# Two conditional attention blocks on 8 cores: matmuls in column tiles, gains moved from the weights to x, output weights' low halves made by GpSimd

## The chip, the cores and the metric

One Trainium2 chip, all 8 of its cores, each on 4 of the 32 batch items, with no traffic between cores. The metric is the device time of the slowest core in microseconds, and the time of a kernel is the median over its runs.

## What is computed

The reference adds two attention blocks to x (32 items of 128 rows by 512 features, float32), one after the other:

```python
x = x + block0(x, attn_bias=fside, mask=bk0)       # scale 1/8, given bias
x = x + block1(x, mask=bf1)                        # l2-normed q and k, bias from a small net
...
xn = layernorm(x) * g_in
q, k, v = xn @ Wq (16 heads of 64), xn @ Wkv       # one key/value head for all 16
sim = q @ [null_k; k].T + bias, causal and key mask
out = softmax(sim) @ [null_v; v]
return layernorm(out @ Wo) * g_out                 # Wo is 1024 x 512
```

Block 1 also divides each query row of each head by its norm, and its bias comes from a two-layer network over relative positions. The inputs are float32, and the kernel keeps float32 accuracy: the large products (projections, output) are three matmuls of type fp32r each (high by high, high by low, low by high), the small ones (scores, values, transposes) are plain float32.

## The kernel before, in words

A core has N = 8 items in all: 4 for layer 0 and the same 4 for layer 1. Items go in pairs for the projections (`project_queries(s, g, r)`, four groups g of four heads, halves r) and one by one after that. For an item and group: `scores(n, g)`, VectorE's `add(n, g)` (bias and row maximum), ScalarE's `exps(n, g)`, VectorE's `sums`, GpSimd's `normalise`, TensorE's `transpose_p`, ScalarE's `copy_p`; for each half of the heads `attend(n, half)` multiplies with v, ScalarE and VectorE split the result into high and low (`split_o`), and `output(n, c)`, 8 chunks of 3 matmuls of 512 columns, sums into bank_y.

There is no loop that orders this. Each engine has its own list of calls, written out by hand, and semaphores tie them together. Every list is served strictly in order: SP's DMA queue, GpSimd, ScalarE, VectorE, TensorE.

The places that the change touches:

- `weights(layer, g)`: ScalarE (L682) writes the high parts, raw weight times g_in, in 4 instructions of 256 columns; VectorE (L980) the low parts. `split_x(n)` (L701, L1068) is one instruction on each.
- `output_lows(layer, c)` (L1043), VectorE: low half of the output weights, 16 instructions of 512 columns. `wo_raw` holds all 8 chunks of a layer, loaded by `load_wo` (L368).
- `attend` (L1392 through the helper `product`): three matmuls with all 128 output partitions. v is stored once with its columns in the lower half and zeros in the upper (k=0), once the other way (k=1), so that two products sum into the same place, and a third (k=2) serves the early queries.
- `query_norms(s, g)` (L1471), layer 1 only: per group 4 matmuls with the squared queries as weights and 2 columns moving, 8 such calls; `clamp_query_norms` on VectorE (L1078) and `query_norms` on GpSimd (L544, power -1/2, 8 columns) follow per group.
- `net_positions` (L1405), the first product of the bias network: 2 rows deep, 512 columns.
- `x_deviation` (L526, L528) and `y_deviation` (L534, L536): GpSimd adds the epsilon and takes the power.
- The last item uses the same `output`, `y_stats` (L1169), `y_center` (L1178), `y_finish` (L1187) as the others, and one store (L412).
- `idle(times)` (L1400): transposes without use that keep TensorE at work while the first x arrives.

Why the second and third product of `attend` are two:

```python
cols = slice(k * P, (k + 1) * P)
return [(v[:, row_of(n), k, :], pt[:, gs, cols].rearrange("p g (r i) -> p g r i", r=2))]
...
product(o[:, :, :, 0, :], passes(2))
product(o[:, :, :, 1, :], passes(0) + passes(1)).then_inc(pv_psum[half], 1)
```

Of the kernel before, what the change touches and what calls it, by code (L numbers as in the profile page):

```python
# [29 lines left out]
H = 16  # L30
# [16 lines left out]
TABLE_WIDTH = P + HALF  # L47
BLOCKS = [(0, LOW), (LOW, LOWS), (LOWS, LOWS + UP), (LOWS + UP, GW)]
# [47 lines left out]
def chunks_split(layer, g):  # L96

    return KC * (len(SPLIT_ORDER) * layer + SPLIT_ORDER.index(g))
# [12 lines left out]
def build(nc, x, bias0, columns, rows, masks, wq, wkv, wo, g_out, net_in, w1, b1, w2, out):  # L111
# [3 lines left out]
    with ExitStack() as ctx:  # L115
# [18 lines left out]
        wo_raw = sb("wo_raw", [P, OC, D])  # L134
# [24 lines left out]
        head_ones = sb("head_ones", [P, 2])  # L159
        minus_half = sb("minus_half", [P, 8])  # L160
# [10 lines left out]
        y_moments_sb = sb("y_moments_sb", [P, 6])  # L171
# [9 lines left out]
        q_squares = sb("q_squares", [P, 2, 2, P])  # L181
        net_e = q_squares[:, :, :, :].rearrange("p a u t -> p (a u) t")
# [3 lines left out]
        k_squares = sb("k_squares", [P, 2, DH])  # L186
# [46 lines left out]

        def wo_chunk(layer, c):
# [18 lines left out]
        def bank_of_y(n):  # L253

            return bank_q[0] if n == N - 1 else bank_y
# [31 lines left out]
        w_ready = sem("w_ready")  # L287
        wo_h_ready = sem("wo_h_ready")
# [13 lines left out]
        q_norm_psum = sem("q_norm_psum")  # L302
        q_clamp = sem("q_clamp")
# [26 lines left out]
        wo_half = sems("wo_half", 2)  # L330
        y_moments = sem("y_moments")
# [16 lines left out]
        def group_index(s, g):  # L348

            return (s - PAIRS // LAYERS) * G + g  # L350

# [4 lines left out]
        def _(sp):  # L356
# [8 lines left out]
            def load_wo(layer):  # L365
                for half in range(2):
                    chunks = slice(half * OC // 2, (half + 1) * OC // 2)
                    sp.dma_start(wo_raw[:, chunks, :], wo[layer, half].rearrange("p (c n) -> p c n", c=OC // 2))\  # L368
                        .then_inc(wo_loaded[layer][half], 16)
# [44 lines left out]
            load_x(0)  # L414
            load_columns()
# [16 lines left out]
            load_wo(0)  # L432
            load_g_out(0)

            sp.wait_ge(w_ready, chunks_split(1, SPLIT_ORDER[0]))
            load_wkv(1)
            for g in range(G):
                load_wq(1, g)
# [9 lines left out]

            sp.wait_ge(wo_ready, OC)
            load_wo(1)  # L450
            for n in range(B, N):
                store(n)

            sp.wait_ge(x_stored, 16 * B)
# [1407 lines left out]
```

## Time and profile before

| what | us |
|---|---|
| median of 3 runs (188.05 to 188.63) | 188.44 |
| the profiled execution, its own time | 187.25 |
| its span, first to last instruction, slowest core | 185.4 |
| spans of the 8 cores | 183.5 to 185.4 |
| TensorE busy | 177.0 (95%) |
| VectorE busy | 131.1 (71%) |
| ScalarE busy | 119.4 (64%) |
| GpSimd busy | 104.4 (56%) |

All rows are those of the slowest core. PE is the matmul side of TensorE and PEld its weight loads, DVE is VectorE, ACT ScalarE, POOL GpSimd, SP the engine that issues most DMAs. Matmul ends are modelled, so the time that a step takes of TensorE is read from one start to the next. A plain float32 matmul stands as two records (x2), an fp32r matmul and a transpose as one.

### The profile page before, as it was taken

How to read it: one execution, taken by the hardware profiler on the slowest of the kernel's cores; microseconds unless marked ns; L12 is line 12 of the kernel's file. 1: busy time of each engine (PE TensorE's matmuls, PEld its weight loads, DVE VectorE, ACT ScalarE, POOL GpSimd, SP SyncE). 2: the span in 40 equal slices, each digit the busy share in tenths (PEclk: the TensorE clock that was granted, in tenths of full speed). 3: DMA queues.
4: the chain of work that ended last, by engine and by line, in shares of the span. 5: the costliest groups of instructions: out<-in, count | busy, mean ns of one | idle time of the engine just before them, and what ended most of it. 6: DMA issues, size and time to landing. Idle time of an engine off the chain costs nothing.

```text
span 185.4 us, 3831 instructions; the slowest of 8 cores (183.5 to 185.4 us)
## 1 busy us (share of the span) xinstructions
PE 177.0 (95%) x1108; PEld 157.2 (85%) x1108; DVE 131.1 (71%) x464; ACT 119.4 (64%) x414; POOL 104.4 (56%) x194
## 2 busy tenths in 40 slices
PE   6699999999999999999999999999999999999980
PEld 6569998699998888888998899999998888888860
DVE  4776758869428696699749598949697399475354
ACT  3471948687998568664984445796788566776200
POOL 1309077888166469723063379857897977564101
PEclk9958999999999999999999999999999999999997
DMA  4999999800004746860000000000000000100111
GB/s 136 249 308 349 321 328 343 284 15 0 0 4 53 94 75 133 214 244 0 0 5 0 0 2 4 0 2 4 0 2 4 2 0 0 41 16 4 57 57 57
DMA packets 7847, 15.77 MB, mean 85 GB/s; under 512 B 1938, under 2 KB 4370, under 8 KB 7188
## 3 DMA queue, kind: packets, MB, share of 16 engines
q1 hardware_dynamic: 7684, 15.28, 28.8%
q10 hardware_dynamic: 144, 0.26, 0.4%
q8 instruction: 9, 0.15, 0.3%
q14 instruction: 10, 0.08, 0.1%
HBM read 13.70 MB, written 1.84 MB: 84 GB/s over the span
## 4 chain that ended last, share of the span: by engine, by line
PE 93%; DMA 2%; DVE 2%; POOL 1%; POOLq 0%; issue 0%
PE bank_q L1392 25%; PE bank_y L1555 21%; PE bank_s L1512 12%; PE bank_o L1392 11%; PE bank_p L1521 6%; PE bank_t L1392 4%; PE bank_q L1471 3%; PE bank_q L1555 3%; PE bank_y L1392 2%; DMA x_all<-in_x 2%; PE bank_t L1438 2%; PE bank_o L1405 1%; PE bank_p L1400 1%; PE bank_y L1438 1%; PE bank_t L1490 0%; DVE x_all L1187 0%
## 5 line engine op out<-in xcount | busy, mean ns | idle before, releaser
L756 ACT ACTIVATE p_raw<-s_sb,neg_m 128x66 f32<-128x66 f32 (+1 forms) x128 | 46.4, 369 | 7.7 <-DVE neg_m L1149 4.2
L1392 PE MATMUL bank_q<-xt_h,wq_h 128*128 128x256 f32 x128 | 37.8, 295 | 0.0
L517 POOL TENSOR_TENSOR p_sb<-p_raw,rden 128x256 f32<-128x256 f32 x32 | 21.9, 684 | 27.2 <-DVE rden L1156 22.9
L1392 PE MATMUL bank_q<-xt_l,wq_h 128*128 128x256 f32 x128 | 36.2, 282 | 0.0
L1392 PE MATMUL bank_q<-xt_h,wq_l 128*128 128x256 f32 x128 | 36.1, 282 | 0.0
L508 POOL TENSOR_TENSOR bias_g<-bias,mask_row 128x260 f32<-128x260 f32 x32 | 22.5, 704 | 12.3 <-issue 5.4
L1512 PE MATMUL bank_s<-kt,qt 128*128 128x132 f32 (+1 forms) x128 | 26.6, 331 | 0.0
L1555 PE MATMUL bank_y<-wo_h,ot_h 128*128 128x512 f32 x56 | 25.3, 452 | 0.0
L1512 PEld LDWEIGHTS bank_s<-kt,qt 128*128 128x128 f32 x128 | 22.6, 189 | 3.2 <-issue 0.4
L764 ACT ACTIVATE pt<-bank_p 128x384 f32<-128x384 f32 x32 | 15.6, 486 | 15.0 <-PE bank_p L1521 14.9
L1392 PEld LDWEIGHTS bank_q<-xt_h,wq_h 128*128 128x128 f32 x128 | 24.5, 192 | 0.3 <-DVE xt_l L1068 0.2
L1392 PEld LDWEIGHTS bank_q<-xt_l,wq_h 128*128 128x128 f32 x128 | 24.6, 192 | 0.1
L756 ACT ACTIVATION_READ_ACCUMULATOR p_raw<-s_sb,neg_m 128x1 f32 x128 | 24.6, 192 | 0.0
L1392 PEld LDWEIGHTS bank_q<-xt_h,wq_l 128*128 128x128 f32 x128 | 24.4, 191 | 0.0
L1392 PE MATMUL bank_o<-pt,v 128*128 128x256 f32 x96 | 23.5, 381 | 0.0
L1555 PE MATMUL bank_y<-wo_h,ot_l 128*128 128x512 f32 x56 | 22.1, 395 | 0.0
L1555 PE MATMUL bank_y<-wo_l,ot_h 128*128 128x512 f32 x56 | 22.1, 395 | 0.0
L1392 PEld LDWEIGHTS bank_o<-pt,v 128*128 128x128 f32 x96 | 17.4, 190 | 2.1
L682 ACT ACTIVATE wq_h<-raw,cols_sb 128x256 fp32r<-128x256 f32 (+1 forms) x40 | 16.2, 482 | 4.6 <-DMA raw<-in_wkv 4.3
L980 DVE SCALAR_TENSOR_TENSOR wq_l<-raw,cols_sb,wq_h 128x256 fp32r<-128x256 f32 (+1 forms) x40 | 15.9, 462 | 2.6 <-ACT wq_h L682 2.5
L1143 DVE SCALAR_TENSOR_TENSOR s_sb<-bank_s,q_rnorm,bias_g 128x130 f32<-128x130 f32 (+1 forms) x64 | 15.9, 311 | 2.3 <-POOL bias_g L509 1.5
L1140 DVE CUSTOM_DVE_ANT_0 s_sb<-bank_s,bias_g 128x130 f32<-128x130 f32 (+1 forms) x64 | 12.7, 253 | 5.7 <-POOL bias_g L509 2.7
(125 smaller groups left out, 367.9 us busy)
## 6 DMA issues: line engine op xcount, KB each, us to landing
raw<-in_wq SPq DMA_DIRECT2D x8, 512.0 KB, 10.6
wo_raw<-in_wo SPq DMA_DIRECT2D x4, 1024.0 KB, 12.9
w_sb<-in_w SPq DMA_DIRECT2D x1, 1024.0 KB, 13.4
out_x<-x_all SPq DMA_DIRECT2D x4, 256.0 KB, 2.0
bias<-in_bias SPq DMA_DIRECT2D x1, 784.0 KB, 10.4
x_all<-in_x SPq DMA_DIRECT2D x3, 256.0 KB, 13.4
bias_table<-net SPq DMA_DIRECT2D x1, 768.0 KB, 10.3
raw<-in_wkv SPq DMA_DIRECT2D x2, 256.0 KB, 6.5
```

The costliest lines, as they stand in the source:

```text
L508: pool.tensor_tensor(low_blocks(to), low_blocks(of), row.unsqueeze(1).broadcast_to([P, 2, LOW]), ALU.add)
L517: pool.tensor_tensor(to[:, 0:2 * P].rearrange("p (e j) -> p e j", e=2), low_blocks(of)[:, :, 2:LOW], r[:, 0:2, :].broadcast_to([P, 2, P]), ...
L682: act.activation(wq_h[:, c, cols], raw_group(g)[:, c, :], ACT.Copy, scale=g_in_sb[:, layer, c:c + 1])\
L756: last = act.activation(p_raw[:, g % 2, lo:hi], s_sb[:, g % 2, lo:hi], ACT.Exp, bias=neg_m[:, h:h + 1], scale=-1.0 if layer_of(n) == 0 els ...
L764: act.activation(pt[:, g, :], bank_p[:, 0:PW], ACT.Copy).then_inc(pt_ready[g], 1)
L980: dve.scalar_tensor_tensor(out=wq_l[:, c, cols], in0=raw_group(g)[:, c, :], scalar=g_in_sb[:, layer, c:c + 1], in1=wq_h[:, c, cols].bitcas ...
L1140: last = dve.tensor_tensor_reduce(out=to, in0=of, in1=b, scale=-1.0, scalar=MOST, op0=ALU.add, op1=ALU.min, accum_out=neg_m[:, h:h + 1])
L1143: last = dve.scalar_tensor_tensor(out=to, in0=of, scalar=q_rnorm[:, slot_of(n), h:h + 1], in1=b, op0=ALU.mult, op1=ALU.add)
L1392: last = pe.matmul(to, a, b, start=(k == 0), stop=(k == len(passes) - 1))
L1512: last = pe.matmul(to, qt[:, k, g, u, :], kt[:, k, :, 0:seen], start=True, stop=True)
L1521: last = pe.transpose(bank_p[:, cols], p_sb[:, g % 2, cols], ident[:, :])
L1555: last = pe.matmul(bank_of_y(n)[:, :], a[:, c, :], b, start=(c == 0 and k == 0), stop=(c == OC - 1 and k == 2))
```

## The change

Stated part by part, and then the core of the diff:

1. `attend`: the second and third product become two matmuls that write 64 output partitions each (column tiles), neither summing onto the other.
2. `query_norms(s)`: once per pair rather than per group. Four matmuls with a 32-column weight (`head_ones`) and 512 squared-query columns moving, each to its own 32 output partitions; ScalarE copies the sums out, 4 transposes bring them back, VectorE clamps in 4 instructions, and GpSimd takes the power in 2 instructions of 16 columns. The norms of an item are ready for all heads at once.
3. g_in is applied to x, not to the weights: `weights` is one instruction per group on each engine (two for the first group), `split_x` four on each. The first key weights' low half is GpSimd's.
4. `output_lows` goes from VectorE to GpSimd. `wo_raw` has half its size, so the second half of a layer is loaded only when the low parts of the first are made, and that wait stands in SP's queue ahead of what follows there.
5. The last item's output is made in two halves of 256 columns, in two banks, and finished and stored by halves.
6. The epsilon add goes to VectorE; x[1] is loaded by SP's queue, not ScalarE's; `net_positions` stands behind the first projections; `idle` is 24, 4 and 10 instead of 20, 4 and 6.
7. Every engine's list is ordered anew.

```diff
-        wo_raw = sb("wo_raw", [P, OC, D])
+        wo_raw = sb("wo_raw", [P, OC // 2, D])
...
+            def load_wo(layer, half):
+                if layer + half > 0:
+                    sp.wait_ge(wo_ready, OC * layer + half * OC // 2)
+                sp.dma_start(wo_raw[:, :, :], wo[layer, half].rearrange("p (c n) -> p c n", c=OC // 2))\
+                    .then_inc(wo_loaded[layer][half], 16)
...
             load_wkv(1)
+            load_wo(0, 1)
             for g in range(G):
                 load_wq(1, g)
...
+            def query_norms(s, a):
+
+                pool.wait_ge(q_clamp, 2 * (s - 2) + a + 1)
+                pool.wait_ge(s_ready[3], 2 * s)
+                pool.tensor_tensor(q_rnorm[:, a, :], q_clamped[:, a, :], minus_half[:, :], ALU.pow).then_inc(q_rnorm_ready, 1)
...
+            def output_lows(layer, first):
+
+
+                pool.wait_ge(wo_h_ready, (OC * layer + first) // 2 + 1)
+                for c in range(first, first + 2):
+                    hi, lo = wo_chunk(layer, c)
+                    pool.tensor_tensor(lo, wo_raw[:, c % (OC // 2), :], hi.bitcast(F32), ALU.subtract).then_inc(wo_ready, 1)
...
-                for c in range(KC):
-                    act.activation(wq_h[:, c, cols], raw_group(g)[:, c, :], ACT.Copy, scale=g_in_sb[:, layer, c:c + 1])\
-                        .then_inc(w_h_ready, 1)
+                for cols, raw_cols in parts_of(layer, g):
+                    act.activation(wq_h[:, :, cols], raw_group(g)[:, :, raw_cols], ACT.Copy).then_inc(w_h_ready, 1)
...
+                for c in range(KC):
+                    act.activation(xt_h[:, c, cols], bank_of_x(n)[:, c * P:(c + 1) * P], ACT.Copy,
+                                   scale=g_in_sb[:, layer_of(n), c:c + 1]).then_inc(xt_h_ready, 1)
...
+            def copy_query_norms(s):
+
+                act.wait_ge(q_norm_psum, s - 1)
+                act.activation(q_sums, bank_q[0][:, :].rearrange("p (a u t) -> p a u t", a=2, u=2), ACT.Copy)\
+                    .then_inc(q_sums_copied, 1)
...
-                    dve.wait_ge(q_rnorm_ready, group_index(pair_of(n), g) + 1)
+                    dve.wait_ge(q_rnorm_ready, n - B + 1)
...
+                for g in range(G):
+                    last = pe.matmul(bank_q[0][g * QUADRANT:(g + 1) * QUADRANT, :], head_ones[:, :],
+                                     q_squares[:, g, :, :, :].rearrange("p a u t -> p (a u t)"), start=True, stop=True)
                 last.then_inc(q_norm_psum, 1)
...
-                product(o[:, :, :, 0, :], passes(2))
-                product(o[:, :, :, 1, :], passes(0) + passes(1)).then_inc(pv_psum[half], 1)
+                up = pt[:, gs, 2 * P:PW].rearrange("p g (r i) -> p g r i", r=2)
+                pe.matmul(o[:, :, :, 0, :], v[:, row_of(n), 2, :], up, start=True, stop=True)
+                for e in range(2):
+                    r, cols = slice(e * DH, (e + 1) * DH), slice(e * P, (e + 1) * P)
+                    p = pt[:, gs, cols].rearrange("p g (r i) -> p g r i", r=2)
+                    last = pe.matmul(o[r, :, :, 1, :], v[:, row_of(n), e, r], p, start=True, stop=True)
+                last.then_inc(pv_psum[half], 1)
...
+            def output_last(c, h):
...
+                for k, (a, b) in enumerate(((ot_h, hi), (ot_h, lo), (ot_l, hi))):
+                    last = pe.matmul(last_y(h), a[:, c, :], b[:, feature_half(h)], start=(c == 0 and k == 0),
+                                     stop=(c == OC - 1 and k == 2))
```

The new order of TensorE's list where the norms of the first pair of layer 1 are made:

```diff
+            attend(3, 0)
+            transpose_p(3, 2)
+            query_norms(2)
             transpose_p(3, 3)
+            scores(4, 0)
             output(3, 0)
+            transpose_query_norms(2)
+            scores(4, 1)
             attend(3, 1)
             output(3, 1)
             output(3, 2)
             output(3, 3)
+            scores(4, 2)
+            scores(4, 3)
```

## Rows read from the trace of the kernel before

**Rows 1.** Page: busy time, and 40 slices of the span in tenths.

```profile
PE 177.0 (95%) x1108; PEld 157.2 (85%) x1108; DVE 131.1 (71%) x464; ACT 119.4 (64%) x414; POOL 104.4 (56%) x194
...
PE   6699999999999999999999999999999999999980
```

**Rows 2.** Chain that ended last, in order of time: start, us, engine, line, count.

```profile
9.61 2.00 PE bank_o L1405 x2
...
31.74 3.43 PE bank_y L1392 x8
...
46.14 1.29 PE bank_o L1392 x6
...
48.20 2.87 PE bank_q L1392 x24
...
62.77 2.10 PE bank_y L1555 x9
...
96.57 0.79 PE bank_q L1471 x8
```

**Rows 3.** Groups of PE by line and form: busy, mean ns, idle before.

```profile
L1392 PE MATMUL bank_o<-pt,v 128*128 128x256 f32 x96 | 23.5, 381 | 0.0
...
L1471 PE MATMUL bank_q<-head_ones,q_squares 128*128 128x2 f32 x64 | 7.7, 242 | 0.0
```

**Rows 4.** Timeline around the network's 16-column product: start, us, instruction, idle before it.

```profile
54.44 0.49 PE L1521 MATMUL bank_p<-ident,p_sb 128*128 128x128 f32 x3
54.86 0.77 PEld L1392 LDWEIGHTS bank_y<-y_t,w_sb 128*16 128x16 f32 x8 [0.17 <-issue]
...
55.84 0.74 PEld L1512 LDWEIGHTS bank_s<-kt,qt 128*128 128x128 f32 x4 [0.21 <-issue]
...
56.52 0.36 PE L1392 MATMUL bank_q<-xt_h,wq_h 128*128 128x256 f32 x1
...
95.38 0.49 PE L1521 MATMUL bank_p<-ident,p_sb 128*128 128x128 f32 x3
...
95.63 0.47 PE L1555 MATMUL bank_y<-wo_h,ot_h 128*128 128x512 f32 x1
```

**Rows 5.** Groups by line and form on ACT, DVE and POOL.

```profile
L709 ACT ACTIVATE qt<-bank_q 128x512 f32<-128x512 f32 x16 | 9.5, 596 | 9.0 <-PE bank_q L1392 9.0
...
L1143 DVE SCALAR_TENSOR_TENSOR s_sb<-bank_s,q_rnorm,bias_g 128x130 f32<-128x130 f32 x32 | 9.7, 347 | 2.3 <-POOL bias_g L509 1.5 <-PE bank_s L1512 0.8
L1143 DVE SCALAR_TENSOR_TENSOR s_sb<-bank_s,q_rnorm,bias_g 128x66 f32<-128x66 f32 x32 | 7.5, 276 | 0.0
...
L1078 DVE TENSOR_SCALAR q_clamped<-bank_q 128x8 f32<-128x8 f32 x8 | 1.3, 159 | 1.1 <-PE bank_q L1471 1.1
...
L517 POOL TENSOR_TENSOR p_sb<-p_raw,rden 128x256 f32<-128x256 f32 x32 | 21.9, 684 | 27.2 <-DVE rden L1156 22.9 <-PE bank_p L1521 4.2
...
L544 POOL TENSOR_TENSOR q_rnorm<-q_clamped,minus_half 128x8 f32<-128x8 f32 x8 | 14.3, 1789 | 3.5 <-DVE q_clamped L1078 3.5
L519 POOL TENSOR_TENSOR p_sb<-p_raw,rden 128x128 f32<-128x128 f32 x32 | 14.1, 440 | 0.0
L528 POOL TENSOR_TENSOR x_rstd<-x_var_eps,minus_half 128x1 f32<-128x1 f32 x8 | 4.9, 608 | 0.7
```

**Rows 6.** Busy time by stretch: PE, PEld, DVE, ACT, POOL, then PEclk, DMA share, GB/s.

```profile
109.00:139.00 30.00, 30.00 (x239) 29.23 (x237) 24.16 (x82) 22.85 (x83) 25.27 (x37) 1.00 0.01 2
```

**Rows 7.** Timeline of the start: weights' parts, x's last split, first projection.

```profile
6.95 1.28 ACT L682 ACTIVATE wq_h<-raw,cols_sb 128x128 fp32r<-128x128 f32 x4 [4.29 <-DMA raw<-in_wkv]
...
8.50 1.14 DVE L980 SCALAR_TENSOR_TENSOR wq_l<-raw,cols_sb,wq_h 128x128 fp32r<-128x128 f32 x4
...
11.35 0.69 DVE L1068 TENSOR_TENSOR xt_l<-bank_y,xt_h 128x512 fp32r<-128x512 f32 x1 [1.11 <-ACT xt_h L701]
```

**Rows 8.** Timeline of the end, behind the last matmul.

```profile
179.82 0.40 PE L1555 MATMUL bank_q<-wo_h,ot_l 128*128 128x512 f32 x1
180.25 0.70 DVE L1169 BATCH_NORM_STATS2 y_moments_sb<-bank_q 128x6 f32<-128x512 f32 x1 [1.92 <-PE bank_q L1555]
...
181.56 0.57 POOL L536 TENSOR_TENSOR y_rstd<-y_var_eps,minus_half 128x1 f32<-128x1 f32 x1
182.16 0.75 DVE L1187 SCALAR_TENSOR_TENSOR x_all<-y_t,y_rstd,x_all 128x512 f32<-128x512 f32 x1 [0.21 <-POOL y_rstd L536]
```

More of the change, by code:

```diff
@@ L93, in layer_of_pair, with halves_of, queries_split, parts_split @@
     return layer_of(2 * s)
-def chunks_split(layer, g):
-    return KC * (len(SPLIT_ORDER) * layer + SPLIT_ORDER.index(g))
+def halves_of(layer, g):
+    return 2 if (layer, g) == (0, 0) else 1
+def queries_split(layer, g, parts):
+    return parts_split(layer, g, parts) - layer - 1
+def parts_split(layer, g, parts):
+    earlier = [(l, h) for l in range(layer + 1) for h in SPLIT_ORDER if l < layer or SPLIT_ORDER.index(h) < SPLIT_ORDER.index(g)]
+    return sum(halves_of(l, h) for l, h in earlier) + min(parts, halves_of(layer, g))
 def wait(e, sem, value):
@@ L232, in raw_group, with parts_of @@
             return part.rearrange("p (c n) -> p c n", c=KC)
+        def parts_of(layer, g):
+            cols = group_columns(g)
+            step = (cols.stop - cols.start) // halves_of(layer, g)
+            return [(slice(at, at + step), slice(at - cols.start, at - cols.start + step))
+                    for at in range(cols.start, cols.stop, step)]
         def wo_chunk(layer, c):
@@ L1554, in output @@
                 for k, (a, b) in enumerate(((ot_h, hi), (ot_h, lo), (ot_l, hi))):
-                    last = pe.matmul(bank_of_y(n)[:, :], a[:, c, :], b, start=(c == 0 and k == 0),
+                    last = pe.matmul(bank_y[:, :], a[:, c, :], b, start=(c == 0 and k == 0),
                                      stop=(c == OC - 1 and k == 2))
@@ L1629, in _ @@
             output(1, 0)
             output(1, 1)
-            transpose_p(2, 2)
             output(1, 2)
+            scores(3, 0)
             output(1, 3)
-            scores(3, 2)
             output(1, 4)
-            attend(2, 0)
-            transpose_p(2, 3)
+            transpose_p(2, 1)
             output(1, 5)
@@ L1681, in _ @@
-            project_queries(2, 3, 1)
-            query_norms(2, 2)
-            scores(4, 1)
-            scores(4, 2)
-            transpose_x(7)
-            query_norms(2, 3)
-            transpose_p(4, 0)
-            scores(4, 3)
+            transpose_p(4, 1)
+            transpose_x(6)
+            attend(4, 0)
+            scores(5, 0)
+            scores(5, 1)
+            transpose_p(4, 2)
+            output(4, 0)
+            output(4, 1)
+            transpose_x(7)
+            transpose_p(4, 3)
@@ L1689, in _ @@
+            output(4, 2)
+            scores(5, 2)
+            attend(4, 1)
+            project_queries(3, 0, 0)
+            project_queries(3, 0, 1)
             project_keys_values(3)
-            project_queries(3, 0, 0)
-            scores(5, 0)
+            project_queries(3, 1, 0)
             transpose_keys_values(3)
-            project_queries(3, 0, 1)
-            transpose_p(4, 1)
-            project_queries(3, 1, 0)
             project_queries(3, 1, 1)
-            query_norms(3, 0)
@@ L1710, in _ @@
+            output(4, 3)
+            query_norms(3)
+            transpose_p(5, 1)
+            output(4, 4)
             scores(6, 0)
-            transpose_p(5, 0)
-            attend(4, 1)
-            output(4, 0)
+            transpose_query_norms(3)
+            attend(5, 0)
+            transpose_p(5, 2)
             scores(6, 1)
-            output(4, 1)
-            transpose_p(5, 1)
-            output(4, 2)
-            project_queries(3, 3, 1)
-            output(4, 3)
-            output(4, 4)
```

817 lines of the change are left out of this document (421 added, 396 removed).

## The prediction

> **What bounds the kernel now.** I read the page first. TensorE is busy for 95% of the span and for 9 tenths or more of every slice but the first two and the last two, while VectorE, ScalarE and GpSimd have a quarter to almost half of the span free [rows 1]. Then the chain of waits, piece by piece: between the first projection and the last output it is a list of TensorE's own steps, one behind the other, whose lengths are their column counts [rows 2]. Twelve fp32r matmuls of 256 columns take 2.87/2 = 1.43 us (0.12 each), three of 512 columns 0.70 (0.23 each), a plain float32 product of 256 columns 1.29/3 = 0.43, one of 512 columns 3.43/4 = 0.86. No other engine's wait stands among them. So the time is the sum of TensorE's work plus a start and an end, and whatever the change takes off VectorE or ScalarE is worth nothing by itself: TensorE covers it. What counts is (a) TensorE's work and (b) waits of TensorE that the new orders open.
>
> **What the change does to TensorE's work.**
>
> Attend. 16 calls with three float32 products of 256 columns, six records, 1.29 us a call [rows 2, 3]. One product stays whole, the other two become 64 columns of weights each. If they run side by side in two tiles, 0.43 is saved per call, 6.9 us in all. If one runs behind the other, nothing is. No row of before has two tiles at once, so these are the ends. Against the saving stands a price for the change of the array's layout. The nearest row is the network's last product, 16 output columns wide, between full-width work [rows 4]. The three transposes ahead of it last 0.42 from their start to its start, where the same three last 0.25 at 95.38. Its eight records last 55.84 - 54.86 = 0.98, where eight half products of 128 columns are 8 x 0.107 = 0.86. The scores behind last 0.68 against 2 x 260 and 2 x 132 columns, about 0.66. And weight loads, which otherwise run ahead of the matmul in front, start late on both sides (0.17 and 0.21 of idle). Together 0.3 us for one excursion. I take 0.3 with side-by-side tiles: 16 x (0.43 - 0.3) = 2.1 us saved. The Trainium skill (TensorEngine Tiling (Array Packing), Key Properties) says that changing the tiling mode drains TensorE; the 0.17 and 0.21 agree with that, and without such a drain the sum would have 4.8 us more of gain here.
>
> Query norms. 8 calls at 0.79 = 6.3 us now, bound by weight loads for 2 columns of work [rows 2, 3]. After: two calls of four float32 products of 512 columns. Side by side one such call is 0.86, one behind the other 3.4. Each is followed by 4 transposes (0.11 each, 0.4 a call) and costs an excursion (0.3). So 2 x (0.86 + 0.4 + 0.3) = 3.1, a saving of 3.2; at the other end 2 x 4.1 = 8.2, a loss of 1.9. I take the same end as for attend.
>
> Net positions. It cost 2.0 us at 9.61, in a stretch in which TensorE waited for x anyway [rows 2]. Now it stands between the first two halves of the projections. It is one float32 product of 512 columns, 0.86 at full clock, and it is 2 rows deep, another layout: 0.86 + 0.3 = 1.2 us lost. If the clock is still at its lower level there, the two records cost 2.0 as before and the loss is 2.3.
>
> Last item. 24 matmuls at 0.23 become 48 at 0.12: 5.6 against 5.8, +0.1. The end gets shorter. Now it is 185.4 - 179.8 = 5.6 us [rows 8]: stats 0.70, aggregate, power on GpSimd, finish 0.75, store. Statistics and finish by halves take off about 0.3 before the first store; center and finish of the second half follow, so the last store leaves about 0.1 to 0.2 later than half of all that, and it is half as large. I take -0.4, between 0 and -1.
>
> Start. The first projection waits for the split of x[1]. That was one instruction of 0.69 on VectorE [rows 7]; now it is four on ScalarE and four on VectorE. The nearest rows, four weight pieces of 128 columns, take 1.28 and 1.14. But ScalarE no longer puts 1.7 us of weights between the two splits. My count ends at 12.2 where it ended at 12.0. I take 0, between -0.5 and +1.
>
> Weights, output lows, epsilon: no TensorE work. GpSimd gets 16 subtractions of 512 columns. From 684 ns for 256 columns and 440 for 128 [rows 5], 1.9 ns a column, one is 1.2 us and all are 19 us, plus 1.2 for the first key weights. GpSimd goes from 104 to about 119 us busy, and VectorE loses 11 us of lows. Queued behind a pair of lows (2.4 us) is `normalise`, and TensorE's transpose_p waits for that. In the thickest stretch GpSimd is 25.3 us busy of 30 [rows 6]; the lows of the second layer's last chunks fall just behind it. The covers elsewhere are several output chunks long.
>
> The half buffer. SP holds load_wo(0, 1), the second layer's query weights and the table store behind four lows. Those I place at about 50 us, the table not before 55, the weights are used from 60 on: covered, at nothing. If the lows came 8 us later, every microsecond more would reach weights(1, 0).
>
> **New waits.** The norms of a pair now come in one batch. Behind transpose_query_norms(2) TensorE has one call of scores (0.65), attend (1.3) and three outputs (2.1), 4.1 us, before scores(4, 2), which needs add(4, 0). The chain until then: clamps 4 x 0.16, the power of 16 columns, four adds (2 x 0.35 + 2 x 0.28 = 1.25). The power costs 608 ns for one column and about 1.65 to 1.79 us for eight [rows 5], so 16 are about 3.1. Sum 5.0 and 0.3 of hand-offs: 1.2 us late. Scores(4, 3) directly behind needs add(4, 1), 2 us on, with 0.65 of cover. That is 2.5 us at worst; the second pair has more cover and perhaps 0.3. Before, groups came one by one and hid this. I take 2.0 for all new waits, between 0 and 6.
>
> **The sum.** -2.1 - 3.2 + 1.2 + 0.1 - 0.4 + 0 + 2.0 = -2.4 us. The profiled execution took 187.25 (span 185.4 and 1.85 around it), so it would be 184.8. The median of the runs is 1.2 above that execution, and taking the difference over gives 188.44 - 2.4 = 186.0.
>
> **Rivals.**
> - Tiles side by side and no layout price where tiles follow a full product. For: in the row that I took the price from, the neighbours are a transpose and scores, not a like product. Against: the late weight loads stand on both sides of it. 19 excursions x 0.3 = 5.7 us less: 180.3. Chance 0.18.
> - Staggered tiles: each product is two records, and the second record of one tile must pass before the first of the next tile is issued. Then only neighbours overlap: three steps of 0.215 instead of two in attend (+0.215 x 16 = 3.4), five of 0.43 instead of two in the norms (+2.6). 192.0, slower. It decides when TensorE issues strictly in order; every row here has starts in order, so nothing speaks against it but that no tiles were there to see. Chance 0.14. 
> - No overlap at all, the change does not do what it says: +6.9 and +5.1, 198.0. Chance 0.04.
> - Waits eat the gain: the batch of norms and GpSimd's longer queue cost 6 us, not 2. For: GpSimd at 25.3 of 30 us [rows 6], a 3.1 us power ahead of every first add. Against: VectorE and ScalarE are relieved. It decides above 4.5 us. 190.0. Chance 0.12, and 0.08 for a sum that comes out near nothing.
> - The forecast, 184.5 to 187.5: 0.44.
>
> **How the numbers follow.** About 0.3% (0.6 us) is what a measurement of this kernel can tell from no change. Faster: forecast and first rival, 0.62. Same: 0.08. Slower: 0.14 + 0.04 + 0.12 = 0.30. The range takes in most of the first rival and of the staggered case: 180.0 to 192.0; serial tiles and the outer parts of both are left out. Since cases of both signs hold weight, the forecast's own range is 184.5 to 187.5.
>
> **What would show it.** In the profile of the changed kernel: the start-to-start time of an attend call (1.29 now; 1.15 as forecast, 0.86 without a layout price, 1.37 staggered, 1.6 serial), and whether the two 64-wide products have nearly equal starts. A norms call of 0.9, 2.1 or 3.4. Idle of TensorE ahead of scores(4, 2) and scores(4, 3), with the add's output or the power as releaser. Idle ahead of transpose_p with GpSimd's normalise as releaser. Net positions near 16 us at 0.86 or 2.0. The forecast is wrong if attend takes as long as now, if TensorE's idle between 13 and 178 us exceeds 4 us, or if the weights' load shows up as a releaser near 60 us.

## The result, and the profile after

The changed kernel takes 1.0337 times the time of before (95% interval 1.0273 to 1.0401): 194.43, 195.66 and 193.88 us, of which 195.66 is the profiled execution, against 188.28. That is some 6 us slower; the forecast was 186.0 and its range ended at 192.0. Ratios leave disturbed executions out. Where a difference of ratios is given in us, it is multiplied by 188.4.

The page of the changed kernel, to be laid beside [rows 1]: span, busy time, and three of the lines in 40 slices of 4.85 us.

```profile
span 193.9 us, 3825 instructions; the slowest of 8 cores (189.7 to 193.9 us)
...
PE 175.9 (91%) x1100; PEld 144.6 (75%) x1100; DVE 122.7 (63%) x460; ACT 119.2 (62%) x411; POOL 121.8 (63%) x191
...
PE   6759999999999999999999973999999969899990
...
POOL 2316864949688977617497899542856868964111
PEclk9966999999999999999999999589999999999998
```

TensorE's busy time fell by 1.1 us, and what is left of the span rose from 185.4 - 177.0 = 8.4 to 193.9 - 175.9 = 18.0. The hole stands in the 24th and 25th slice (112 to 121 us, digits 7 and 3), where GpSimd's digit is 9, and the granted clock's is 5 and then 8 right behind it. Smaller holes are the 6 at 155 us and the 8 at 165.

The work itself came out much as forecast. The groups of TensorE's matmuls by form, against [rows 3]:

```profile
L1621 PE MATMUL bank_o<-pt,v 128*64 128x256 f32 x64 | 10.9, 421 | 0.0
L1617 PE MATMUL bank_o<-pt,v 128*128 128x256 f32 x32 | 10.2, 401 | 0.0
...
L1544 PE MATMUL bank_q<-raw,head_ones 128*32 128x512 f32 x16 | 2.1, 603 | 0.0
```

And the timeline of the net positions, of an attend and of a norms call (start, us, instruction), read from one start to the next:

```profile
17.41 1.36 PE L1478 MATMUL bank_o<-wo_raw 2*128 2x512 f32 x2
18.70 0.39 PE L1465 MATMUL bank_q<-xt_h,wq_h 128*128 128x256 f32 x1
...
102.15 0.59 PE L1617 MATMUL bank_o<-pt,v 128*128 128x256 f32 x2
102.67 0.65 PE L1621 MATMUL bank_o<-pt,v 128*64 128x256 f32 x4
103.26 0.55 PE L1602 MATMUL bank_p<-ident,p_sb 128*128 128x128 f32 x3
103.73 1.06 PE L1544 MATMUL bank_q<-raw,head_ones 128*32 128x512 f32 x8
104.73 0.55 PE L1602 MATMUL bank_p<-ident,p_sb 128*128 128x128 f32 x3
...
106.56 0.60 PE L1552 MATMUL bank_q<-ident,raw 128*128 128x128 f32 x4
106.99 0.72 PE L1593 MATMUL bank_s<-kt,qt 128*128 128x260 f32 x3
```

The net positions take 1.29 us, attend 0.52 + 0.59 = 1.11, the four products of a norms call take 1.00 together (1.21 in the second call, at 147.58), and its transposes 0.43.

What TensorE waited for (engine, line: us in total, times, longest), where before had only the two waits of the start:

```profile
PE bank_p L1602 <- POOL p_sb L549: 5.8, 4, 2.9
PE bank_t L1465 <- DVE xt_l L1123: 3.2, 1, 3.2
PE bank_p L1473 <- POOL minus_half L500: 1.5, 1, 1.5
PE bank_s L1593 <- DVE s_sb L1202: 1.3, 2, 0.7
PE bank_t L1511 <- DVE xn L1115: 0.5, 1, 0.5
PE bank_y L1637 <- DVE ot_l L1221: 0.3, 1, 0.3
```

`transpose_p` waits four times, 5.8 us, for the last piece of a `normalise`. GpSimd's timeline ahead of the longest of these shows why:

```profile
107.51 2.93 POOL L571 TENSOR_TENSOR q_rnorm<-q_clamped,minus_half 128x16 f32<-128x16 f32 x1 [1.11 <-DVE q_clamped L1136]
110.41 2.50 POOL L603 TENSOR_TENSOR wo_l<-wo_raw,wo_h 128x512 fp32r<-128x512 f32 x2
...
116.95 2.91 POOL L571 TENSOR_TENSOR q_rnorm<-q_clamped,minus_half 128x16 f32<-128x16 f32 x1
119.84 0.61 POOL L547 TENSOR_TENSOR p_sb<-p_raw,rden 128x256 f32<-128x256 f32 x1
120.41 0.40 POOL L549 TENSOR_TENSOR p_sb<-p_raw,rden 128x128 f32<-128x128 f32 x1
```

VectorE's side of the same piece, the reciprocal that `normalise(4, 1)` needs:

```profile
115.99 0.17 DVE L1215 RECIPROCAL rden<-esum 128x4 f32<-128x4 f32 x1
```

From 107.5 to 124 GpSimd is idle once. The reciprocal is there at 116.16, but the power of the pair's second item, for which nobody asks before item 5 is added, is one instruction of 2.91 us ahead of it in the queue. TensorE's timeline there:

```profile
111.72 0.90 PE L1593 MATMUL bank_s<-kt,qt 128*128 128x260 f32 x4 [0.60 <-DVE s_sb L1202]
113.28 0.90 PE L1593 MATMUL bank_s<-kt,qt 128*128 128x260 f32 x4 [0.66 <-DVE s_sb L1202]
...
117.54 0.40 PE L1637 MATMUL bank_y<-wo_h,ot_l 128*128 128x512 f32 x1
120.86 0.90 PE L1602 MATMUL bank_p<-ident,p_sb 128*128 128x128 f32 x3 [2.92 <-POOL p_sb L549]
121.56 1.06 PE L1511 MATMUL bank_t<-ident,xn 128*128 128x128 f32 x4
122.41 1.15 PE L1617 MATMUL bank_o<-pt,v 128*128 128x256 f32 x2
123.49 1.12 PE L1621 MATMUL bank_o<-pt,v 128*64 128x256 f32 x4
```

Behind the 2.92 us of idle time every step takes about twice as long: attend 1.08 + 1.06, where it was 0.52 + 0.59 at 102.15. That is the lower of the clock's two levels (1.2 GHz). The Trainium skill (TensorE: Matmul & The Clock Gate, Part 1) ties the granted clock to TensorE's recent activity; the fall behind the idle time agrees.

The idle time doesn't always bring the fall. All eight cores of this execution wait 2.9 us there. From the start of those transposes to the next ones it then takes 6.4 us on cores 0 and 3, 5.1 to 5.4 on cores 1, 2, 5 and 7, and 3.8 on cores 4 and 6, where the clock stayed up. The slowest core is one of those that pay in full, 2.6 us.

### The profile page after: what moved, and what is told of

Its sections match the earlier page's. It is cut to its first block, busy times and chain, and to the rows that moved or that the text cites. A ratio compares the mean times of both kernels' runs of the same rounds, so it can differ in the third digit from the quotient of the medians.

```text
span 193.9 us, 3825 instructions; the slowest of 8 cores (189.7 to 193.9 us)
## 1 busy us (share of the span) xinstructions
PE 175.9 (91%) x1100; PEld 144.6 (75%) x1100; DVE 122.7 (63%) x460; ACT 119.2 (62%) x411; POOL 121.8 (63%) x191
## 4 chain that ended last, share of the span: by engine, by line
PE 69%; POOL 9%; DVE 8%; issue 7%; DMA 3%; ACT 2%; SPq 1%; POOLq 1%; DVEq 0%; ACTq 0%
PE bank_q L1465 21%; PE bank_y L1637 16%; PE bank_s L1593 9%; PE bank_p L1602 5%; PE bank_t L1465 4%; PE bank_o L1621 4%; POOL q_rnorm L571 3%; PE bank_q L1650 3%; PE bank_o L1617 3%; DMA raw<-in_wkv 3%; PE bank_y L1465 2%; DVE s_sb L1202 2%; PE bank_t L1511 2%; POOL wo_l L603 1%; POOL p_sb L549 1%
## 5 line engine op out<-in xcount | busy, mean ns | idle before, releaser
L547 POOL TENSOR_TENSOR p_sb<-p_raw,rden 128x256 f32<-128x256 f32 x32 | 21.4, 667 | 26.7 <-DVE rden L1215 23.1
L1465 PE MATMUL bank_q<-xt_h,wq_l 128*128 128x256 f32 x128 | 36.6, 286 | 0.0
L1593 PE MATMUL bank_s<-kt,qt 128*128 128x132 f32 (+1 forms) x128 | 28.2, 349 | 1.3 <-DVE s_sb L1202 1.3
L1637 PE MATMUL bank_y<-wo_h,ot_h 128*128 128x512 f32 x56 | 24.6, 439 | 0.3 <-DVE ot_l L1221 0.3
L603 POOL TENSOR_TENSOR wo_l<-wo_raw,wo_h 128x512 fp32r<-128x512 f32 x16 | 22.7, 1448 | 0.0
L1602 PE MATMUL bank_p<-ident,p_sb 128*128 128x128 f32 x96 | 16.6, 282 | 5.9 <-POOL p_sb L549 5.8
L1602 PEld LDWEIGHTS bank_p<-ident,p_sb 128*128 128x128 f32 x96 | 11.6, 143 | 12.6 <-POOL p_sb L549 8.4
L1221 DVE SCALAR_TENSOR_TENSOR ot_l<-bank_o,cols_sb,ot_h 128x512 fp32r<-128x512 f32 x16 | 11.9, 742 | 7.2 <-ACT ot_h L827 7.0
```

The source lines that it names most:

```text
L547: pool.tensor_tensor(to[:, 0:2 * P].rearrange("p (e j) -> p e j", e=2), low_blocks(of)[:, :, 2:LOW], r[:, 0:2, :].broadcast_to([P, 2, P]), ...
L603: pool.tensor_tensor(lo, wo_raw[:, c % (OC // 2), :], hi.bitcast(F32), ALU.subtract).then_inc(wo_ready, 1)
L1221: dve.scalar_tensor_tensor(out=ot_l[:, cs, :], in0=bank_o[:, :].rearrange("p (c t) -> p c t", c=4), scalar=null_v_col, in1=ot_h[:, cs, :]. ...
L1465: last = pe.matmul(to, a, b, start=(k == 0), stop=(k == len(passes) - 1))
L1593: last = pe.matmul(to, qt[:, k, g, u, :], kt[:, k, :, 0:seen], start=True, stop=True)
L1602: last = pe.transpose(bank_p[:, cols], p_sb[:, g % 2, cols], ident[:, :])
```

## The experiments

The first block undoes one part of the change, the second does one part alone, the third builds up from before, the fourth undoes two.

**No powers.** `query_norms` on GpSimd multiplies; the norm division of the queries is left out.

```diff
- pool.tensor_tensor(q_rnorm[:, a, :], q_clamped[:, a, :], minus_half[:, :], ALU.pow)
+ pool.tensor_tensor(q_rnorm[:, a, :], q_clamped[:, a, :], minus_half[:, :], ALU.mult)
```

> The changed kernel with GpSimd's power of the query norms (4 instructions of 16 columns, 2.9 us each) replaced by a multiplication; the division by the norm is left out, and nothing else. Theory, GpSimd's queue with the 2.9 us powers ahead of the adds and ahead of normalise(4,1): TensorE's waits at scores(4,2), scores(4,3), transpose_p(4,1), scores(6,2), scores(6,3) and transpose_p(6,x) go, and with them the 3 us at the lower clock near 121 us: 8 to 12 us less than the changed kernel, 182 to 186 us. Rival, the output weights' low halves (16 x 1.4 us on GpSimd) are the cause: 1 to 3 us less, 191 to 193 us. Rival, TensorE's new tile work is itself slower in place: no difference beyond 1 us.

Measured: 185.19 us, ratio 0.9827 (0.977 to 0.9884). Against the changed kernel 0.051, or 9.6 us. What TensorE still waits for:

```profile
PE bank_t L1465 <- DVE xt_l L1123: 2.7, 1, 2.7
PE bank_p L1473 <- POOL minus_half L500: 1.5, 1, 1.5
PE bank_t L1511 <- DVE xt_l L1123: 0.5, 1, 0.5
```

All waits for `s_sb` and `p_sb` are gone. The four powers, 11.7 us on an engine that is 63% busy, are the whole loss and more. In the changed kernel's profile TensorE waits 5.8 + 1.3 + 0.3 = 7.4 us behind the start, of which 0.5 is left here, and the slowed steps above cost 2.6. That makes 9.5, against the 9.6 of the timed runs.

**Low halves back on VectorE**, the half buffer kept, each pair placed beside its use.

```diff
# GpSimd's list
- output_lows(l, c)
# VectorE's list: behind net_norm, net_silu, sums(2, 0), values_out(1), sums(3, 3), sums(4, 1), sums(5, 0), sums(5, 2)
+ output_lows(l, c)
```

> The changed kernel with the output weights' low halves back on VectorE, at like places in its list; half-size raw buffer, tiles and norms in one batch stay. Theory of the powers: 1 to 4 us less than the changed kernel (190 to 193 us), since normalise(4,0) and (4,1) start 2.5 us earlier but the powers stay. Rival, the low halves on GpSimd: 6 to 9 us less, 185 to 188 us.

Measured: 1.0416 (1.0351 to 1.048). Taking 19 us off GpSimd gains nothing, not even the 1 to 4 us expected; TensorE's wait for `p_sb` is 6.4 us in four, 3.6 the longest.

**The second power behind `normalise(4, 2)`.**

```diff
- query_norms(2, 1)
  normalise(4, 1)
...
  normalise(4, 2)
+ query_norms(2, 1)
```

> The changed kernel with one line of GpSimd's list moved: query_norms(2,1), 2.9 us, stands behind normalise(4,2) and no longer ahead of normalise(4,1). Theory, that one power makes TensorE wait 2.9 us at transpose_p(4,1) and then pay about 3 us at the lower clock: the wait and the clock loss go, 4 to 6 us less, 188 to 190 us. Rival, the GpSimd queue as a whole is behind there and the wait only moves to transpose_p(4,2) or scores(5,2): less than 2 us.

Measured: 1.0327 (1.0273 to 1.0382), no change. The wait has only moved. TensorE's waits in this kernel:

```profile
PE bank_t L1511 <- DVE xt_l L1123: 3.1, 1, 3.1
PE bank_p L1602 <- POOL p_sb L549: 2.8, 3, 1.2
```

So the rival holds. The power runs at 120.38 now, and what stands behind it there is `x_deviation(7)`, which VectorE needs for x[7] and, behind that in its own queue, for the split of x[6], on which `transpose_x(7)` waits.

**Powers of 8 columns**, one half ahead of a normalisation and one behind.

```diff
- query_norms(2, 1)
  normalise(4, 1)
+ query_norms(2, 1, 0)
...
  normalise(4, 2)
+ query_norms(2, 1, 1)
# likewise (2, 0), (3, 0) and (3, 1); output_lows(1, 6) goes behind (3, 0)
```

> The changed kernel with each power of 16 columns cut into two of 8 (1.65 us each by the rows of before, 13.2 us in all instead of 11.7), and group 0 and 1 of an item wait for the first half only; on GpSimd the halves stand one behind the other or one normalise apart. Theory, the length of one uninterrupted power ahead of adds and normalises makes the waits: 2 to 4 us less than the changed kernel, 190 to 192 us. Rival, the sum of GpSimd's work behind the batch is what TensorE waits for, however it is cut: no difference, or 0 to 1 us more.

Measured: 1.0362 (1.0317 to 1.0408), no gain. That is what the rival said: the sum of the work counts, however it is cut. But the edit isn't clean. The wait for `p_sb` fell to 2.6 us, and moving `output_lows(1, 6)` made a new one of 3.0 at an output, so the run can't tell the two apart.

**Norms by group**, eight powers of 8 columns, each as soon as its group is projected, the rest of the change kept.

```diff
- query_norms(s)  transpose_query_norms(s)  copy_query_norms(s)
+ query_norms(s, g)   # after each group's projection, as before
```

> The changed kernel with the query norms as before: per group, 16 calls less of column tiles, no copy and no transposes back, 8 powers of 8 columns placed as soon as each group is projected. TensorE's work for norms is 6.5 us again instead of 3.1, so 3.2 us more work. Theory, the batch of norms is what costs: its 10 us of waits and low clock go, 187 to 189 us, 5 to 7 us less than the changed kernel in spite of more TensorE work. Rival, the price of the powers alone, in any form: 195 us or more, since 13 us of powers are on GpSimd as well and TensorE has more to do.

Measured: 1.0364 (1.0308 to 1.0419), no gain, where the theory had 5 to 7 us. TensorE is 178.5 us busy of 193.9. The wait for `p_sb` is 1.1 us, but there are new ones of 1.7 in three for ScalarE's squares, ahead of the norms. Less idle time (15.4 for 18.0) is paid for with more work: the batch's saving is given back.

**A filler for the clock.** 24 useless transposes of the identity ahead of `transpose_p(4, 1)`.

```diff
  output(3, 7)
+ fill(24)
  transpose_p(4, 1)
```

> The changed kernel with 24 transposes without use (0.107 us each, 2.6 us) in front of transpose_p(4,1), where TensorE stands idle for 2.9 us and its granted clock then falls to the lower level for some 5 us. If that fall is worth what I read from the rows (steps there take twice their time, 3 us): 2 to 3 us less than the changed kernel, 191.5 to 192.5 us. If the clock falls anyway or another engine sets the pace there: no difference, within 1 us.

Measured: 1.0246 (1.016 to 1.0332), from two executions. The two ratios lie 1.7 us apart, but their intervals overlap, so the timed gain is not settled. The trace settles what the filler does. Core 4 (mean granted clock 0.999):

```profile
114.49 2.78 PE L1661 MATMUL bank_t<-ident 128*128 128x128 f32 x24
117.57 0.55 PE L1602 MATMUL bank_p<-ident,p_sb 128*128 128x128 f32 x3 [0.30 <-POOL p_sb L549]
...
121.35 0.49 PE L1602 MATMUL bank_p<-ident,p_sb 128*128 128x128 f32 x3
```

The stretch that took up to 6.4 us in the changed kernel takes 3.78 here, and the same on cores 0, 1, 5, 6 and 7 (cores 2 and 3 stood at 0.852 over the whole span and don't bear on it). So the fall comes from the idle time and costs a core up to 2.6 us, beside the wait itself.

**Parts done alone in the kernel of before.** Column tiles in `attend`:

```diff
- product(o[:, :, :, 0, :], passes(2))
- product(o[:, :, :, 1, :], passes(0) + passes(1)).then_inc(pv_psum[half], 1)
+ pe.matmul(o[:, :, :, 0, :], v[:, row_of(n), 2, :], up, start=True, stop=True)
+ for e in range(2):
+     last = pe.matmul(o[r, :, :, 1, :], v[:, row_of(n), e, r], p, start=True, stop=True)
+ last.then_inc(pv_psum[half], 1)
```

> The kernel before with one part of the change alone: attend's second and third product as two matmuls of 64 output columns in column tiles. If the tiles run side by side with a layout price as read in the changed kernel (a call of 1.10 to 1.15 us for 1.23 to 1.29), TensorE saves 16 x 0.13 to 0.19 us and nothing else binds: 2 to 3 us faster than before, 185.3 to 186.3 us. If other engines take up what TensorE gives: within 0.5 us of before. If tiles cost: slower.

Measured: 187.04 us, 0.9941 (0.991 to 0.9973), faster by 1.1 us (0.5 to 1.7), where 2 to 3 were expected. TensorE's busy time fell by 2.2 us, from 177.0 to 174.8. No version that leaves nothing out is faster. The last item in halves on top of it:

```diff
- output(7, c)
+ output_last(c, 0)
+ output_last(c, 1)
# and the statistics, finish and store by halves, as in the change
```

> The kernel before with two parts of the change: attend's column tiles and the last item in halves of 256 columns with two stores. If the end gets 0.4 us shorter as predicted: 0.3 to 0.6 us below the kernel with tiles alone, 186.5 us. If the second half's center, finish and store stand behind the first and eat it: that of tiles alone, 187.0 us, within 0.3.

Measured: 0.9959 (0.9935 to 0.9983): the halves of the last item are worth nothing that can be told. And before without powers (the norm division left out):

```diff
- ... minus_half ..., ALU.pow)
+ ... minus_half ..., ALU.mult)
```

> The kernel before with GpSimd's power of the query norms (8 instructions of 8 columns, 1.65 to 2.0 us each, 14.3 us in all) replaced by a multiplication; the division by the norm is left out. Theory, the powers cost only where a batch of norms stands in front of the adds: before they are covered wholly, and the time is that of before within 0.5 us. Rival, GpSimd's powers cost time in any order and the changed kernel only inherits it: 3 us or more below before.

Measured: 1.0006 (0.9981 to 1.0031). The powers of the norms (eight of 8 columns here, 14.3 us busy) are free in the kernel of before; the four of 16 columns cost 9.6 us in the changed one.

**Low halves on GpSimd, in the kernel of before**, full buffer, in pairs ahead of their use.

```diff
# VectorE's list
- output_lows(l, c)
# GpSimd's list: behind masked_bias(1, 3), normalise(1, 1), masked_bias(2, 1), normalise(1, 3),
# masked_bias(4, 0), query_norms(2, 3), normalise(4, 3), query_norms(3, 1)
+ output_lows(l, c)
```

> The kernel before with one part of the change alone: the 16 subtractions of the output weights' low halves on GpSimd in pairs, full-size raw buffer, lists otherwise untouched. 16 x 1.3 = 21 us more on GpSimd, 11 us less on VectorE. If covered: within 0.5 us of before. If transpose_p waits for a normalise behind a pair of lows: 1 to 4 us slower, with GpSimd's normalise as releaser.

Measured: 194.59 us, 1.0342 (1.0275 to 1.0408): 6.4 us lost by this part alone. GpSimd's timeline at the longest wait of TensorE:

```profile
140.26 2.51 POOL L569 TENSOR_TENSOR wo_l<-wo_raw,wo_h 128x512 fp32r<-128x512 f32 x2 [2.09 <-ACT wo_h L709]
...
145.39 0.40 POOL L519 TENSOR_TENSOR p_sb<-p_raw,rden 128x128 f32<-128x128 f32 x1
```

And TensorE's there:

```profile
145.85 0.55 PE L1513 MATMUL bank_p<-ident,p_sb 128*128 128x128 f32 x3 [2.37 <-POOL p_sb L519]
...
147.20 0.42 PE L1384 MATMUL bank_q<-xt_h,wq_h 128*128 128x256 f32 x1
147.42 0.42 PE L1384 MATMUL bank_q<-xt_l,wq_h 128*128 128x256 f32 x1
```

The queue held 2.09 us of waiting for ScalarE's high half, 2.51 of low halves and two bias additions ahead of the normalisation. Afterwards a projection matmul takes 0.21 rather than 0.12, from one start to the next.

**Everything but the new orders**: before's lists, norms by group and full buffer, with x scaled, the epsilon on VectorE, x[1] loaded by SP, tiles, last item in halves, and low halves on GpSimd.

```diff
+ attend, split_x, weights, last_* as in the change; output_lows on GpSimd as in the run above
# all lists in the order of before
```

> All parts of the change but three: the norms stand per group as before, the raw buffer has its full size, and every engine's list is in the order of before (low halves on GpSimd put near where VectorE had them). Attend's tiles, gains on x, the last item in halves, epsilon on VectorE, first key weights and all low halves on GpSimd stay. Compared with the norms by group in the new orders (1.036 of before). Theory, the new orders leave TensorE nothing to do while item 4 fills the softmax chain and while GpSimd takes powers: with before's orders the waits in the second layer go and the kernel is at 0.99 to 1.00 of before, 187 to 188.5 us. Rival, other parts (gains on x with its longer split, 21 us more of subtraction on GpSimd) make the waits: 1.02 or more, 192 us.

Measured: 197.97 us, 1.0518 (1.0429 to 1.0607), slower than the changed kernel. The theory that the new orders alone are the fault fell here; with the low halves on VectorE they do cost something, as the run with both costs of GpSimd undone shows.

**The same with the low halves on VectorE**, at before's places.

```diff
# GpSimd's list
- output_lows(l, c)
# VectorE's list, one chunk at a time, as before
+ output_lows(l, c)
```

> e9_orders_before with the output weights' low halves back on VectorE at the places of the kernel before (one at a time); so the kernel before with every other part of the change (x scaled, column tiles, split last item, first weights in one piece) but no new order, no batch of norms and no half buffer. Theory A (GpSimd's 20 us of low halves are what costs, as in e10_before_lows_pool, where they alone cost 6.4 us): the 9.6 us of e9_orders_before fall by 6 to 9, ratio 1.00 to 1.02. Theory B (the other parts cost about as much by themselves, through ScalarE's and VectorE's longer split of x ahead of the projections): ratio 1.03 to 1.05, with TensorE's waits for xt_l near e9_orders_before's 4.5 us.

Measured: 190.73 us, 1.012 (1.0098 to 1.0142). Theory A holds: low halves on GpSimd are 7.5 of the 9.8 us above. The other 2.3 us, 3.0 above the version with tiles and halves, belong to what is left between the two: x scaled, the weights' new pieces, the first key weights on GpSimd, the epsilon add and the load of x[1]. TensorE's waits in this kernel point at x's split:

```profile
PE bank_t L1473 <- DVE xt_l L1111: 3.9, 2, 3.3
PE bank_p L1481 <- POOL minus_half L503: 1.5, 1, 1.5
PE bank_t L1519 <- DVE xt_l L1111: 1.2, 2, 0.8
PE bank_q L1473 <- issue: 1.1, 1, 1.1
```

The 3.3 of the first line stand ahead of the first projection, which starts at 13.15 us, as it does in the version with tiles and halves (13.17). Behind the start there are 0.8, 0.3 and 0.6 us for `xt_l` and the 1.1 without a named releaser: 2.8 in all, where that version has none.

**Low halves on GpSimd without powers**, in the kernel of before (norm division left out).

```diff
# e10_before_lows_pool, and
- ... minus_half ..., ALU.pow)
+ ... minus_half ..., ALU.mult)
```

> e10_before_lows_pool with the power in query_norms replaced by a multiplication (leaves out the norm division of the queries). Theory A (GpSimd's queue is what is full: powers are free beside low halves on VectorE, and low halves would be free without powers): ratio 0.995 to 1.01. Theory B (each pair of low halves, 2.5 us in one piece, delays by itself a normalise or bias that TensorE's chain needs, powers or not): ratio 1.02 to 1.035, and the wait of about 2 us at the third item's output in layer 0, where there are no powers, stays in both cases.

Measured: 1.0276 (1.0251 to 1.0301). Theory B: what costs is a piece of 2.5 us (and its wait for ScalarE) ahead of a due normalisation. Without powers 1.2 us come back, less than the two intervals can tell from nothing, and the same wait of 2.4 us for `p_sb` is in this profile too. GpSimd was 57% busy.

**Both costs of GpSimd undone in the changed kernel**: norms by group and low halves on VectorE.

```diff
# e7_norms_by_group, and output_lows moved as in e2_lows_dve
```

> The changed kernel with both costs of GpSimd undone: norms by group as before (eight powers of 8 columns) and the low halves on VectorE, the half buffer, column tiles and own orders kept. Theory A (either load alone already fills GpSimd's queue where it is late, so undoing one gained nothing in e2_lows_dve and e7_norms_by_group): ratio 0.99 to 1.01. Theory B (in the changed kernel's order there is a further wait, on the split of x or the half buffer): 1.02 to 1.04.

Measured: 1.0327 (1.0304 to 1.035). That is theory B's range, but not for the waits it named. TensorE's longest wait behind the start is 0.8 us, and it is 177.8 us busy of 192.9: the long waits are gone, and so is the batch's saving of work; many small gaps stay.

**No powers and low halves on VectorE** (norm division left out).

```diff
# e1_no_power, and output_lows moved as in e2_lows_dve
```

> e1_no_power with the low halves on VectorE as well (leaves out the norm division of the queries). If GpSimd's low halves cost something of their own once the powers are gone, the ratio is below e1_no_power's 0.983, down to 0.96; if they are covered there, or VectorE loses as much, 0.98 to 0.99.

Measured: 0.9877 (0.9847 to 0.9907), the same as without powers alone or slightly worse. In the changed kernel's own order the low halves on GpSimd are covered.

**Powers of 8 columns and low halves on VectorE.**

```diff
# e6_power_halves, and output_lows moved as in e2_lows_dve
```

> The changed kernel with its batch of norms kept, but GpSimd lightened and its long pieces cut: powers of 8 columns each, placed around the normalisations (as in e6_power_halves), and the low halves on VectorE (as in e2_lows_dve). Theory A (GpSimd's queue: together the two edits free it, though each alone gained nothing): TensorE's idle time after 20 us falls from 7.3 us to 3 or less, ratio 0.985 to 1.01. Theory B (the batch makes the first scores of a pair wait for a chain clamp, power, add, sums, normalise of which GpSimd's load is only one link; VectorE's queue is as full): the waits stay, ratio 1.02 to 1.04.

Measured: 1.0205 (1.0162 to 1.0249), the low end of theory B's range. GpSimd is 104.3 us busy, as much as before the change, no power is longer than 1.7 us, and still the wait for `p_sb` is 3.6 us in three and that for `xt_l` behind the start 1.8 more. 2.5 us of the 9.6 come back. So neither GpSimd's total nor the length of one instruction is the whole of it. That a batch makes all its powers due together, however they are cut, would fit, but no run shows it by itself.

**No power in the first pair alone** (norm division of items 4 and 5 left out).

```diff
- ALU.pow
+ ALU.mult if s == 2 else ALU.pow
```

> The changed kernel with a multiplication for the power of the first pair of layer 1 alone (two of the four; leaves out the norm division of the queries of items 4 and 5). e1_no_power, without all four, gained 9 us. If each pair costs about the same, 4 to 5 us are gained, ratio 1.00 to 1.015; if the wait of the first pair (2.2 us at the scores, 2.9 us at transpose_p(4, 1) and the slow steps behind it) is the larger share, 6 to 7 us, ratio 0.99 to 1.00; if the waits of the first pair only push the second pair's, so that one hides the other, under 3 us, ratio above 1.015.

Measured: 0.9989 (0.9961 to 1.0017). The first pair's powers cost 0.0348, or 6.6 us, the second pair's 3.1. Busy time of each engine in the stretch of the first pair (PE, PEld, DVE, ACT, POOL, then PEclk, DMA share and GB/s), first in the changed kernel:

```profile
105.00:127.00 22.00, 17.49 (x76) 12.30 (x75) 14.23 (x48) 10.95 (x43) 18.49 (x24) 0.85 0.14 49
```

and without that pair's powers:

```profile
105.00:125.00 20.00, 19.11 (x101) 14.04 (x101) 17.79 (x61) 13.80 (x55) 14.20 (x26) 1.00 0.15 54
```

The second stretch holds more of TensorE's list, 101 records to 76. GpSimd is busy for 84% of the one and 71% of the other; TensorE idles 4.5 us in the one and 0.9 in the other, where the clock stays at full.

## Why the prediction was wrong

The sign was wrong, and one term of the sum made it so: with the measured 9.6 us in place of the 2.0 for new waits, the sum gives 193.6, and 1.0337 times 188.28 is 194.6.

**Bound and work: right.** TensorE's list bounds the kernel, and its steps fell about as said. Attend: forecast 2.1 us saved; with the tiles alone the calls go from 19.7 us (16 at 1.23 in the mean; the 1.29 taken from the rows was the slower kind) to 18.0, and the tiles gained 1.1 in the timed runs. The layout's price, 0.3 a call in the forecast, is 1.11 - 0.86 = 0.25. Tiles run side by side (0.59 us for the two), so the staggered and serial rivals fell, and the rival without a price fell too. Norms: forecast 3.2 saved; 6.6 became 1.00 + 1.21 + 2 x 0.43 = 3.1. Net positions: forecast 1.2, measured 1.29 with the clock just rising, against 2.0 in its old place. Last item: its steps are 0.12 each. The forecast's -0.4 for the end didn't come: from the start of the last matmul to the end it is 193.9 - 188.3 = 5.6 us, as before, and tiles with and without the halves can't be told apart. Half buffer: covered as forecast, TensorE has no wait between the start and 111 us. Without powers, hence without the waits, the changed kernel is 3.3 us faster than before; the sum without its term for waits said 4.4.

**New waits: the step that failed.** It took 2.0 us, "between 0 and 6"; the powers cost 9.6, and the idle time between 13 and 178 us, named as a sign at 4, is 7.4. The piece of it that I worked out was nearly right: scores(4, 2) and (4, 3) wait 0.60 + 0.66 for the chain clamp, power, add, where I had 2.5 at worst. What it left out is what stands *behind* the power on GpSimd. A batch makes two powers of 2.9 us due at once, and the second, ahead of `normalise(4, 1)`, stopped TensorE for 2.92 us. I read GpSimd's 25.3 busy us of 30 [rows 6] and called the cover several output chunks long, without laying the queue's order beside TensorE's list. The second omission: behind this stall the clock fell on six of eight cores, and the slowest core paid 2.6 us; the sum had no such term.

That the powers cost 9.6 us in the batch is shown by leaving them out. That one power ahead of one normalisation is the cause is only what the longest wait shows: moving that power gained nothing, halving all four gained nothing, halving them with 17.5 us less busy time on GpSimd gained 2.5, and the norms by group gained nothing in these orders.

The rival "waits eat the gain" had the mechanism at 0.12 and priced it at 6 us, which is why its 190.0 was still too low.

**Low halves: right for this order, not in general.** Costed at nothing, and the two runs that put them back on VectorE gained nothing. In the order of before the same move costs 6.4 to 7.5 us. The duration was mis-sized, 1.2 us against a mean of 1.45 here and 1.28 in the kernel of before with nothing but that moved.

**The split of x: right at the start, left out behind it.** "I take 0, between -0.5 and +1", with the first projection at 12.2 us. It starts at 11.99, where before it started at 12.73 in its profile; the 3.2 us wait ahead of it is time that before filled with the net positions and transposes. Counted from x's first statistics (3.37 us against 5.04) it is 0.9 later, still inside the range. But the split comes again for every later item, and for that the sum had no term. In the orders of before it makes waits of 1.7 us there, part of the 3.0 above. In the profile of the changed kernel no wait behind the start names `xt_l`; without powers one of 0.5 us does.

**What stays open.** With norms by group, the new orders and the half buffer together gain 2.9 us where low halves are on GpSimd (1.0518 to 1.0364, intervals that all but touch) and lose 3.9 where they are on VectorE (1.012 to 1.0327). The orders are made for the load, but which of their moves gain or lose was not taken apart. Nor was an order found in which the batch keeps its saving of 3.5 us of TensorE's work and its powers are covered.

## What to carry to other kernels

An engine with a third of its time free still delays what stands behind a piece of work in its queue. Cutting the piece into shorter instructions didn't cure that here. When work is batched or moved to such an engine, write out its queue beside the bound engine's list, and ask of each long piece what is behind it and when that is due; busy shares, even of 30 us, don't answer that. A stall of the bound engine must be priced with the slower steps that may stand behind it on the slowest core. And take a redesign apart: one of its parts alone, the tiles, was the gain of 0.6%, and the rest cost 4%.

## What the runs showed of the hardware

- A pair of column tiles of 64 outputs runs side by side: two plain float32 products of 256 columns took 0.59 us from start to start, where one of full width is 0.43. Four tiles of 32 outputs with 512 columns took 1.00 and 1.21, where one of full width is 0.86.
- GpSimd's power takes 590 ns for 1 column, 708 for 2, 1.65 us (halved powers) to 1.79 (before, in the mean) for 8 and 2.92 for 16: in these tiles it grows by about 0.16 us a column.
- After 2.9 us without work in a dense stream, TensorE's clock fell on six of eight cores and stayed up on two. With 24 useless transposes in that gap it stayed up on all six cores whose mean granted clock was 0.98 or more.
- GpSimd and VectorE slow each other. In the changed kernel a pair of low halves took 3.98 us rather than 2.50 while VectorE ran a subtraction of 1024 columns with two inputs in SBUF, which had started first and took 1.22, near the shortest of its kind. A VectorE finish of 512 columns beside the same pair took 1.07 rather than 0.75:

```profile
97.23 1.22 DVE L1039 TENSOR_TENSOR wq_l<-raw,wq_h 128x1024 fp32r<-128x1024 f32 x1
...
97.32 3.98 POOL L603 TENSOR_TENSOR wo_l<-wo_raw,wo_h 128x512 fp32r<-128x512 f32 x2
...
99.08 1.07 DVE L1279 SCALAR_TENSOR_TENSOR x_all<-y_t,y_rstd,x_all 128x512 f32<-128x512 f32 x1
```

The Trainium skill (SBUF — State Buffer, Who interferes with whom) has a VectorE instruction with two SBUF inputs contend with a GpSimd instruction that reads SBUF, and the issue order decide who is blocked. The trace agrees: the subtraction, which came first, kept its time, and what came later got longer.
